# Fetching keys and values tile by tile in the second pass of a cross-attention

## What was changed

Keys and values are fetched in the second pass tile by tile (256 KB each) through eight slots each, which fill the same memory as the two blocks did; each slot has its own semaphores, and TensorE waits for them at each tile. A slot is refilled once its tile has been used. The keys are held and stored in tile order, so a fetched tile is 2 KB on each partition in one piece. The self-attention's weights are loaded in parts of 1024 columns (512 KB), one part after every third tile (after those shown, two parts each of `kbk` and `kbv` and eight of `wo`), where whole matrices were loaded before (the first four right after the projection; `kbk`, `kbv` and four parts of `wo` between later blocks). In the diff, `R(o, ...)` is a view of the core's memory at column `o`.

```diff
+RING = 8
-             kb=(8192, 10240), vb=(12288, 14336),
+             kb=8192, vb=12288,
-        k_new = [R(o, 4, KB) for o in L1X_T["k"]]
+        k_new = [R(o, 4, 4, P) for o in L1X_T["k"]]
-        k_old = [R(o, 4, KB) for o in L1X_T["kb"]]
-        v_old = [R(o, 4, D) for o in L1X_T["vb"]]
+        k_old = [R(L1X_T["kb"] + 512 * k, 4, P) for k in range(RING)]
+        v_old = [R(L1X_T["vb"] + 512 * k, D) for k in range(RING)]
-        k_spill = nc.dram_tensor("k_spill", (BLOCKS, P, 4, KB), F32).ap()
+        k_spill = nc.dram_tensor("k_spill", (BLOCKS, P, 4, 4, P), F32).ap()
...
-            def fetch(b):
-                n, nt = KEYS[b], TILES[b]
-                if b < 2:
+            def fetch(T):
+                b, kt, slot = T // 4, T % 4, T % RING
+                if T >= RING:
+                    sp.wait_ge(st_done, T - RING + 1)
+                else:
                     sp.wait_ge(*dve_s["q4"])
                     sp.wait_ge(ctx_split, BLOCKS)
-                else:
-                    sp.wait_ge(st_done, first_t[b - 1])
                 sp.wait_ge(k_spilled[b % 2], 16 * (b // 2 + 1))
-                sp.dma_start(k_old[b % 2][:, :, 0:n], k_spill[b, :, :, 0:n]).then_inc(k_back[b % 2], 16)
-                if b >= 2:
-                    sp.wait_ge(pv_done, first_t[b - 1])
+                sp.dma_start(k_old[slot], k_spill[b, :, kt]).then_inc(k_back[slot], 16)
+                if T >= RING:
+                    sp.wait_ge(pv_done, T - RING + 1)
                 if b >= FILLED_BLOCKS:
                     sp.wait_ge(v_spilled[b % 2], 16 * values_spilled_by(b))
-                sp.dma_start(v_old[b % 2][:, 0:nt, :], v_spill[b, :, 0:nt, :]).then_inc(v_back[b % 2], 16)
+                sp.dma_start(v_old[slot], v_spill[b, :, kt, :]).then_inc(v_back[slot], 16)
...
-            fetch(0)
-            fetch(1)
+            for T in range(RING):
+                fetch(T)
             spill_values(BLOCKS - 2)
             spill_values(BLOCKS - 1)
-            sp.wait_ge(proj_done, PROJECTED)
-            load(R(w["qa"], 1536), "qa5", "l1a_q")
-            load(R(w["kva"], 1024), "kva", "l1a_q")
-            load(R(w["qbn"], 6144), "qbn", "l1a_q")
-            load(R(w["qbp"], 6144), "qbp", "l1a_q")
-            for b in range(2, BLOCKS):
-                fetch(b)
...
+            def part(dst, name, k, group):
+                n = A[name].shape[1]
+                o, e = 1024 * k, min(n, 1024 * k + 1024)
+                sp.dma_start(R(w[dst] + o, e - o), A[name][:, o:e]).then_inc(L[group], 16)
+            for T in range(RING, NT):
+                fetch(T)
+                k, rest = divmod(T - RING, 3)
+                if rest:
+                    continue
+                if k == 0:
+                    sp.wait_ge(proj_done, PROJECTED)
+                if k < 2:
+                    part("qa", "qa5", k, "l1a_q")
+                elif k < 3:
+                    part("kva", "kva", k - 2, "l1a_q")
+                elif k < 9:
+                    part("qbn", "qbn", k - 3, "l1a_q")
+                elif k < 15:
+                    part("qbp", "qbp", k - 9, "l1a_q")
...
             def scores(b, g):
-                    m = mm(pk[:, j, 0:n], qT[r, g, :], k_new[b % 2][r, g, 0:n], start=True, stop=True)
+                    m = mm(pk[:, j, 0:n], qT[r, g, :], k_new[b % 2][r, 0:nt, g, :], start=True, stop=True)
             def turned_scores(T):
-                if kt == 0:
-                    pe.wait_ge(k_back[b % 2], 16 * (b // 2 + 1))
+                pe.wait_ge(k_back[T % RING], 16 * (T // RING + 1))
             def weigh(T):
-                if kt == 0:
-                    pe.wait_ge(v_back[b % 2], 16 * (b // 2 + 1))
+                pe.wait_ge(v_back[T % RING], 16 * (T // RING + 1))
...
-                    m = nc.scalar.activation(k_new[b % 2][:, g, 0:n], pk[:, 4 + i % 4, 0:n], ACT.Identity,
+                    m = nc.scalar.activation(k_new[b % 2][:, 0:nt, g, :],
+                                             pk[:, 4 + i % 4, 0:n].rearrange("p (t k) -> p t k", k=P), ACT.Identity,
```

More of the change, by code:

```diff
@@ L69 @@
 L1X_W = dict(raw_k=35584, wq=8192, wpT=42752, wp=44800, rows=46848, raw=(10240, 12288))
-L1X_T = dict(wqT=8192, k=(0, 2048), v=(4096, 6144), kb=(8192, 10240), vb=(12288, 14336), p=(16384, 18432),
+L1X_T = dict(wqT=8192, k=(0, 2048), v=(4096, 6144), kb=8192, vb=12288, p=(16384, 18432),
              oT=22528, sum=20480, qT=23808, mx=23040)
@@ L243, in build @@
         max_done = sem("block_max_done")
-        k_back = [sem("keys_loaded_even"), sem("keys_loaded_odd")]
-        v_back = [sem("values_loaded_even"), sem("values_loaded_odd")]
+        k_back = [sem(f"keys_loaded_{k}") for k in range(RING)]
+        v_back = [sem(f"values_loaded_{k}") for k in range(RING)]
         st_done = sem("turned_scores_done")
@@ L377, in spill_keys @@
             def spill_keys(b):
-                n = KEYS[b]
+                nt = TILES[b]
                 sp.wait_ge(proj_copied, copied_after(b, "k", 3))
-                sp.dma_start(k_spill[b, :, :, 0:n], k_new[b % 2][:, :, 0:n]).then_inc(k_spilled[b % 2], 16)
+                sp.dma_start(k_spill[b, :, 0:nt], k_new[b % 2][:, 0:nt]).then_inc(k_spilled[b % 2], 16)
             def spill_values(b):
@@ L408, in _ @@
                     spill_values(b)
-            fetch(0)
-            fetch(1)
+            for T in range(RING):
+                fetch(T)
             spill_values(BLOCKS - 2)
             spill_values(BLOCKS - 1)
-            sp.wait_ge(proj_done, PROJECTED)
             w = L1A_W
-            load(R(w["qa"], 1536), "qa5", "l1a_q")
-            load(R(w["kva"], 1024), "kva", "l1a_q")
-            load(R(w["qbn"], 6144), "qbn", "l1a_q")
-            load(R(w["qbp"], 6144), "qbp", "l1a_q")
-            for b in range(2, BLOCKS):
-                fetch(b)
[L421 to L428, removed]
+            def part(dst, name, k, group):
[17 more added lines that the diff above has]
+                    part("qbp", "qbp", k - 9, "l1a_q")
+                elif k < 17:
+                    part("kbk", "kbk", k - 15, "l1a_k")
+                elif k < 19:
+                    if k == 17:
+                        sp.wait_ge(*pe_s["wpT4"])
+                        sp.dma_start(R(L1A_T["rows"], D), A["rows5"].broadcast_to([P, D])).then_inc(L["l1a_k"], 16)
+                    part("kbv", "kbv", k - 17, "l1a_k")
+                elif k < 27:
+                    if k == 19:
                         sp.wait_ge(s_done, 4 * BLOCKS)
@@ L432, in _ @@
                             sp.wait_ge(v_spilled[odd], 16 * values_spilled_by(BLOCKS - 1 - (BLOCKS - 1 - odd) % 2))
-                    o = 2048 * ((b - 7) // 2)
-                    sp.dma_start(R(w["wo"] + o, 2048), A["wo5"][:, o:o + 2048]).then_inc(L["l1a_o"], 16)
+                    part("wo", "wo5", k - 19, "l1a_o")
             moe = A["moe"]
@@ L861, in scores @@
             def scores(b, g):
-                n = KEYS[b]
+                n, nt = KEYS[b], TILES[b]
                 pe.wait_ge(proj_copied, copied_after(b, "k", g))
@@ L867, in scores @@
                     r = slice(32 * j, 32 * j + 32)
-                    m = mm(pk[:, j, 0:n], qT[r, g, :], k_new[b % 2][r, g, 0:n], start=True, stop=True)
+                    m = mm(pk[:, j, 0:n], qT[r, g, :], k_new[b % 2][r, 0:nt, g, :], start=True, stop=True)
                 m.then_inc(s_done, 1)
             def turned_scores(T):
-                b, kt = T // 4, T % 4
-                if kt == 0:
-                    pe.wait_ge(k_back[b % 2], 16 * (b // 2 + 1))
+                pe.wait_ge(k_back[T % RING], 16 * (T // RING + 1))
                 if T >= 1:
@@ L883, in turned_scores @@
                         r = slice(32 * j, 32 * j + 32)
-                        m = mm(pk[:, (4 * T + j) % 7, g * P:(g + 1) * P], k_old[b % 2][r, g, kt * P:(kt + 1) * P],
+                        m = mm(pk[:, (4 * T + j) % 7, g * P:(g + 1) * P], k_old[T % RING][r, g, :],
                                qT[r, g, :], start=False, stop=(g == 3), skip_group_check=True)
@@ L895, in weigh @@
                         h = 4 * g + j
-                        m = mm(pk[32 * j:32 * j + 32, 7, g * P:(g + 1) * P], v_old[b % 2][:, kt, 32 * h:32 * h + 32],
+                        m = mm(pk[32 * j:32 * j + 32, 7, g * P:(g + 1) * P], v_old[T % RING][:, 32 * h:32 * h + 32],
                            p_T[T % 2][:, j, g * P:(g + 1) * P], start=(T == 0 and g == 0), stop=(T == NT - 1),
@@ L965, in _ @@
             pe.wait_ge(*dve_s["xT5"])
-            pe.wait_ge(L["l1a_q"], 64)
+            pe.wait_ge(L["l1a_q"], 16 * 15)
             project(1, R(w["qa"], KC, 384), xT, 384, KC).then_inc(*pe_s.done("ql5"))
@@ L983, in _ @@
             ckT = R(t["kT"], 2, P)
-            pe.wait_ge(L["l1a_k"], 48)
+            pe.wait_ge(L["l1a_k"], 16 * 5)
             project_T(0, R(w["kbk"], 1, 2048), ckT, H, 1).then_inc(*pe_s.done("kn5"))
@@ L1011, in _ @@
             pe.wait_ge(*act_s["o5"])
```

(4 more changed lines are left out.)

## The computation

```python
q = qdq(xn) @ qdq(wq).T + bq            # 128 x 512, 16 heads of 32
k, v = split(ctx @ wkv.T + bkv)         # 12544 x 512 each
s = einsum("qhd,khd->hqk", q, k) * 32 ** -0.5
o = einsum("hqk,khd->qhd", softmax(s), v)
x = x + qdq(o) @ qdq(wp).T + bp
# then layer 1's self-attention (its weights are the "next layer's weights"), then the experts
```

## Where the time went without the edit

| | |
|---|---|
| median of three runs | 1421.61 us |
| the profiled execution's own time | 1417.26 us |
| its span | 1415.4 us |
| TensorE matmuls busy (PE) | 1284.5 us, 91% |
| VectorE busy (DVE) | 757.3 us, 54% |
| ScalarE busy (ACT) | 511.6 us, 36% |
| GpSimd busy (POOL) | 248.5 us, 18% |
| bytes moved by DMA | 253.93 MB, mean 179 GB/s |
| key and value blocks fetched back | 25 each, 1024 KB (the last 512 KB), median 5.0 and 5.3 us from issue to landing |

### One profiled run, no edit

The page is one execution under the profiler, slowest core; times in us unless marked ns, Lnnn a source line. Parts: engine busy times, 40 slices in busy tenths (PEclk is TensorE's granted clock), DMA queues, the critical chain, the costliest instruction groups (busy, mean ns, idle before and its releaser), DMA issues.

```text
span 1415.4 us, 26980 instructions
## 1 busy us (share of the span) xinstructions
PE 1284.5 (91%) x12218; PEld 945.4 (67%) x12218; DVE 757.3 (54%) x571; ACT 511.6 (36%) x707; POOL 248.5 (18%) x114
## 2 busy tenths in 40 slices
PE   5999999999999999999999999889989996868765
PEld 5876798887766666667776775677778784855211
DVE  1533778996336665543333335378979994243100
ACT  0220554775223222222322221367768781012000
POOL 5320316554312332221211210000000000000000
PEclk9999989999999999999999999999999996879988
DMA  9577535333333333414223322686666552352895
GB/s 273 218 294 304 186 127 170 120 123 131 141 119 119 119 119 136 149 74 160 108 89 146 122 75 89 252 342 254 246 239 216 214 174 86 143 222 89 325 418 244
DMA packets 51650, 253.93 MB, mean 179 GB/s; under 512 B 6208, under 2 KB 7744, under 8 KB 29072
## 3 DMA queue, kind: packets, MB, share of 16 engines
q1 hardware_dynamic: 44480, 238.24, 45.5%
q10 hardware_dynamic: 6048, 11.01, 2.4%
q0 software_dynamic: 1008, 2.95, 0.6%
HBM read 200.54 MB, written 51.64 MB: 178 GB/s over the span
## 4 chain that ended last, share of the span: by engine, by line
PE 72%; DVE 13%; issue 8%; DMA 5%; SPq 1%; ACT 1%; POOL 0%; DVEq 0%; POOLq 0%; ACTq 0%
PE pk L847 18%; PE pk L594 9%; PE pk L857 9%; PE pk L868 7%; DVE big L1661 6%; PE pk L896 5%; PE pk L884 4%; PE pk L563 3%; PE pk L571 3%; DMA big<-in_moe 3%; PE pk L804 2%; DVE big L1640 2%; PE pk L879 2%; PE pk L1052 2%; PE pk L550 1%
## 5 line engine op out<-in xcount | busy, mean ns | idle before, releaser
L1640 DVE TENSOR_REDUCE big<-pk 128x4 f32<-128x2048 f32 (+1 forms) x100 | 224.9, 2249 | 265.8 <-PE pk L868 265.6
L1094 ACT ACTIVATE big<-pk 128x512 f32<-128x512 f32 (+5 forms) x136 | 81.2, 608 | 439.9 <-PE pk L857 143.3
L1661 DVE TENSOR_TENSOR big<-big 128x2048 f32<-128x2048 f32 x97 | 222.3, 2292 | 32.7 <-ACT big L1273 17.0
L1257 ACT ACTIVATE big<-pk,cols 128x512 f32<-128x512 f32 (+1 forms) x100 | 67.9, 679 | 249.9 <-PE pk L847 249.9
L508 POOL TENSOR_TENSOR fill_l<-big,fill_h 128x512 fp32r<-128x512 f32 x56 | 105.1, 1882 | 155.1 <-ACT fill_h L1094 155.1
L1273 ACT ACTIVATE big<-pk 128x1536 f32<-128x1536 f32 (+2 forms) x98 | 123.8, 1264 | 0.0
L868 PE MATMUL pk<-big 32*128 32x512 f32 (+1 forms) x800 | 112.9, 633 | 7.4 <-DVE big L1640 7.4
L896 PE MATMUL pk<-big 128*32 128x128 f32 x3136 | 110.8, 278 | 8.0 <-issue 6.4
L884 PEld LDWEIGHTS pk<-big 32*128 32x128 f32 x3136 | 107.5, 189 | 13.8 <-issue 10.1
L884 PE MATMUL pk<-big 32*128 32x128 f32 x3136 | 108.1, 272 | 9.1 <-issue 9.1
L896 PEld LDWEIGHTS pk<-big 128*32 128x32 f32 x3136 | 82.0, 110 | 22.7 <-issue 10.1
(11 more groups left out here) (309 smaller groups left out, 2120.1 us busy)
## 6 DMA issues: line engine op xcount, KB each, us to landing
big<-in_moe SPq DMA_DIRECT2D x32, 1024.0 KB, 15.9
big<-in_ctxT SPq DMA_DIRECT2D x24, 1024.0 KB, 6.9
k_spill<-big SPq DMA_DIRECT2D x24, 1024.0 KB, 4.6
big<-k_spill SPq DMA_DIRECT2D x24, 1024.0 KB, 5.0
big<-v_spill SPq DMA_DIRECT2D x24, 1024.0 KB, 5.3
big<-in_moe SPq DMA_DIRECT2D x32, 512.0 KB, 17.8
v_spill<-big SPq DMA_DIRECT2D x10, 1024.0 KB, 4.8
v_spill<-big SPq DMA_DIRECT2D x36, 256.0 KB, 3.4
```

What stands on the lines that cost most here:

```text
L1094: return nc.scalar.activation(dst, src, ACT.Copy)
L1640: V.tensor_reduce(peak[:, b, 4 * g:4 * g + 4], pk[:, 0:4, 0:KEYS[b]], AX, ALU.max).then_inc(max_done, 1)
L1661: V.tensor_tensor(p_sum, p_sum, p_T[T % 2], ALU.add).then_inc(added, 1)
```

## A guess before measuring

VectorE was taken as the second pass's floor, 97 steps of 2.40 us or 233 us, with about 21 us of 254 lost to gaps. Winning back half, about 10 us, gave 1411 us, range 1400 to 1424.

## Measured

The edit cost 1.1% of the run time.

The changed kernel takes 1432.98 us (median of nine runs, 1425.81 to 1439.73), the kernel before 1417.64 us (nine runs, 1412.72 to 1423.73): a ratio of 1.0109, 95% interval 1.0085 to 1.0134. It is slower by about 15 us.

What follows compares the result with a forecast made beforehand.

Steps and rivals of the forecast that it cites:

- VectorE's 2.40 us per tile: Second pass: VectorE's adds to the running sum repeat every 2.40 us and are the floor, 97 steps or 233 us.
- the 21 us above it: Second pass: about 21 us of 254 us lost to gaps, which on TensorE stand under "issue", not key or value waits.
- the estimated 918: Start of the second pass: VectorE's first add put at 918 us, estimated from the first scores at 914.8.
- SyncE's added issues: Second pass: 147 more fetch issues at 0.32 us each sit on SyncE, which is off the path.
- the waits per tile on TensorE: Second pass: further waits on TensorE, at most two a tile, eat into a slack of 0.06 us.
- the new key layout in the first pass: First pass: the strided key writes and scores should cost nothing.
- instructions arrive late behind long transfers: Second pass: 1 MB blocks and 3 MB weight loads delay instructions; smaller transfers win back half of 21 us, about 10.
- The evidence the prediction leaned on: Second pass: 854 TensorE instructions in 900 to 950 us at 300 GB/s, 1369 in 1050 to 1100 at 225 GB/s.
- the sign that was forecast: Second pass: shorter transfers let instructions arrive sooner, closing gaps and making the kernel about 10 us faster.
- Bytes stay the same: Second pass: the DMA load keeps its bytes, so some gaps remain; half of the 21 us was taken back.
- Spreading the weights over 81 tiles: Second pass: weights in 512 KB parts, started after the pass has begun, counted within the gain of about 10 us.
- The path to slower that was named: Second pass: waits cost TensorE 0.16 us a tile, no gap closes, TensorE is floor at 2.50 us: 1431 us; slower 0.11.

## Review

### Why the prediction was wrong

**The main cause.** The change made TensorE's instructions arrive late more often. TensorE's program comes by DMA, in blocks of 16 KB, on a queue beside that of the data, and TensorE runs through a block, about 126 weight loads and their matmuls, in 4.3 us (1.85 tiles of 2.34 us). Every gap lies at the edge of a block and ends 1.2 to 1.5 us after the packet with the next block has landed. Tile-sized fetches bring the data in 29,804 packets instead of 8,255 over the pass, and the gaps at block edges went from 11 with 15.5 us to 21 with 27.3 us; the pass, from VectorE's first addition to its last, grew from 251.9 to 270.3 us. With the fetches of keys and values left out, and everything else of the changed kernel kept, the gaps fell to 1.9 us, the pass to 232.8 us and the kernel to 1400.3 us. With the tile fetches alone, weights whole as before, the kernel was 0.88% slower, with the weights in parts alone 0.38%, with both 1.09%.

**What was right.** The prediction took VectorE's 2.40 us per tile for the floor, 233 us for the pass, and put the 21 us above it down to TensorE's gaps under "issue", due to instructions that come late behind DMA traffic. With the fetches left out the pass took 232.8 us, so the mechanism was right. That the figures agree so closely is luck: 97 additions are 96 steps apart, 230.0 us, and the first one came at 919.9 us, not at the estimated 918; in the 21 us the two slips cancel (251.9 less 230.0 is 21.9). It was also right that SyncE's added issues (146, not 147) and the waits per tile on TensorE (2.33 us a tile between gaps, before and after) cost nothing that shows. Nor does the new key layout in the first pass: the first addition came at 917.5 to 922.1 us in four kernels with it, at 919.6 to 920.9 us in four without.

**The step that failed.** "My reading is that instructions arrive late behind long transfers", and so cutting them to 256 KB and 512 KB would give back half of the 21 us. The runs show the opposite sign: with less in one transfer, the gaps became more. Fetches of 1 MB, 512 KB and 256 KB gave passes of 251.9, 260.0 and 267.0 us with the same weights, and gaps of 15.5, 22.5 and 21.9 us. The same 1 MB fetches in 2 KB pieces alone made the pass 258.9 us. The evidence the prediction leaned on, few matmuls in 900 to 950 us at 300 GB/s, belongs to a first load of 7 MB, and of that stretch the reading was true: with the weights alone in parts, the first 16 steps between additions took 40.5 us instead of 46.0. With the tile fetches as well they took 45.3 us; the fetches took back what the weights had given.

The Trainium skill, in "DMA: Bandwidth & Descriptors", section "Queues, rings and completion order", says that each DMA engine takes its queues in turn, a whole packet at a time. By that rule instructions should wait less behind short packets than behind long ones, which is the sign that was forecast. The runs do not show that sign: packets of 24 KB took 0.92 us and those of 2 KB 0.107 us, and with the short ones more instruction blocks were late. The page counts several descriptors to a packet, and no run here shows whether the trace's packets are the page's.

**"Bytes stay the same"** was all that the prediction said of the load. It is true of bytes, not of the DMA engines' time: from 912 to 1190 us the packets' times, summed and divided by 16 engines, rose from 171 to 202 us. That sum goes with the loss but does not set it alone: 2 KB pieces inside 1 MB fetches raised it only to 176 us and cost 0.34% of the kernel's time, 7.0 us of the pass in the profiles, and tile fetches alone raised it to 199 us for 15.1 us.

**Spreading the weights over 81 tiles** was counted as a gain; by itself it cost 0.38% (0.05 to 0.72). Before, the last weights landed at 1055 us, and from 1050 us on the kernel made 20 and 21 additions per 50 us; in the changed kernel they come until 1145 us, and it made 18.

**The path to slower that was named**, waits on TensorE of 0.16 us a tile, is not what happened; its time, 1431 us, is near the measured one by chance.

**What stays open** is how short fetches delay an instruction block. The instruction packets themselves took no longer (mean 1.04 us over the pass, before and after), so they start late. Counted from TensorE's entry into a block, an estimate from the edges at 256 instructions, the packet with the next block started after a median of 1.6 us without fetches (at most 3.4), 1.7 us in the kernel before (4.7) and 2.4 us in the changed one (5.6). When it was asked for isn't in the trace. Cutting a block into four transfers with 8 KB pieces was to part the number of transfers from the size of the pieces, but TensorE then waited 81.5 us for keys, and the question wasn't answered.

### What to carry to other kernels

Where an engine idles under "issue" in the middle of a group of instructions and at equal distances in its program, suspect its instruction fetch: see whether the gaps end a fixed time after an instruction packet has landed, and look at what else the DMA engines do. Cutting transfers finer is then no cure by itself: fewer and larger fetches in longer pieces were the better neighbours here. A run that leaves the traffic out tells how much is to be had, here about 16 us below the kernel before, and should come ahead of any rearrangement of it.

### What the runs showed of the hardware

Instruction fetch is not always hidden. The Trainium skill, in "Runtime: NRT & Kernel Launch", section "Instruction fetch mechanics", has instructions come in blocks of 16 KiB while the current block runs, the cost mostly hidden. The block size agrees (52 packets, 0.85 MB), and so does the order: by the estimate above, the packet with the next block started 0.1 us or more after TensorE had entered the block ahead of it, before and after, so the fetch runs one block ahead. Hidden the cost is only when there is little data traffic: 1.9 us of gaps in a pass of 232.8 us with the data queue at 20%, 15.5 us in 251.9 us at 63%, 27.3 us in 270.3 us at 72%.

A gap can cost more than itself. After TensorE had stood still for 2.65 us, changed kernel (matmuls in order, then the stretch):

```profile
1058.26 1.06 PE L897 MATMUL pk<-big 32*128 32x128 f32 x32
...
1062.31 1.65 PE L907 MATMUL pk<-big 128*32 128x128 f32 x25 [2.65 <-issue]
1063.89 0.80 PE L892 MATMUL pk<-neg_max_rows,ones_r 32*128 32x512 f32 x4
1064.49 1.48 PE L897 MATMUL pk<-big 32*128 32x128 f32 x32
```

```profile
1060.00:1064.00 4.00, 1.69 (x29) 1.30 (x28) 3.73 (x2) 1.39 (x2) 0.00 (x0) 0.74 0.60 194
```

The granted clock was at 1.2 GHz for part of that stretch (mean 0.74), and the next group of 32 score matmuls took 1.48 us instead of 1.06. Not every gap is followed by this: after the longest, 2.82 us up to 1080.35, the clock stayed up. Over the pass the trace has 13.7 us at the lower clock in the changed kernel and 6.8 us before, at most 3.4 us of lost work between them.
